# Decoder layer, self-attention: the value products of a group of 32 queries in one block

## The chip, the cores and the metric

One core of one Trainium2 chip runs the whole program. The metric is the device time of one execution in microseconds (us), as the median of several runs. Three runs of the kernel before took 609.51, 612.58 and 613.57 us.

## What is computed

The reference is one decoder layer in float32 over two batch rows of 512 tokens with 128 features: self-attention, cross-attention to 32 memory tokens and an expert layer, each followed by a residual and a layer norm. The change lies in the self-attention alone, cut here to what matters:

```
q, k, v = heads(x @ Wq + bq), heads(x @ Wk + bk), heads(x @ Wv + bv)   # 16 heads of 8
scores  = q k^T;   rel = q rel_key^T;   bias = rel at clip(j - i + 255, 0, 255)
attn    = softmax(where(j <= i, (scores + bias) * 8 ** -0.5, -inf))
out     = (attn @ v) @ Wo + bo
x       = layernorm(x + out)
```

It is causal: a query sees the keys up to its own place, so late queries have more work than early ones.

## The kernel before

**Groups and tiles.** The 512 queries of a batch row are cut into 16 groups of 32 (`GI = 32`, `G = 16`); with two rows there are 32 groups, numbered `gg`, and `g = gg % 16` is the place in the row. A group is four score tiles (`GT = 4`), each of 8 queries times 16 heads, which fill 128 partitions, against the `32 * (g + 1)` keys that the group sees. The keys come in `chunks(g)` chunks of 128: one chunk for g = 0 to 3, two for 4 to 7, three for 8 to 11, four for 12 to 15. The last chunk holds 32, 64, 96 or 128 keys in turn.

**What happens to a group.**
1. GpSimd builds `q_heads` and `q_pos` (lines 324 and 337).
2. TensorE makes score tile t in PSUM bank t (`scores_a`, lines 618 to 620).
3. VectorE takes the maximum of each row (`max_a`, line 946), ScalarE the exponential into `prob_a` and its row sum (`exp_a`, line 441).
4. TensorE transposes each chunk of `prob_a` (four transposes, line 559, called by `transposes_a`). Only banks 4 and 5 take the result, in turn, so the transposes of a chunk wait until the chunk two before has been copied out (`evacuated`).
5. The copy to `probT_a` is made by VectorE (line 1082, into it from bank 4) for a chunk with an even running number, by ScalarE (line 411, from bank 5) for an odd one. The running number of chunk 0 is even in all groups of two and of four chunks, and in the groups g = 8 and 10; it is odd in g = 9 and 11.
6. `pv_a` makes the value products. With chunk 0 comes a small matmul that spreads the reciprocals of the row sums to all partitions (line 653). Each chunk then has four matmuls of 32 columns (line 659), one to each quarter of the array's columns (`tile_position`), which add up over the chunks in bank 6.
7. VectorE takes the result out (`take_out`, lines 1033 to 1038).

**The order of the work** is written out by hand for each engine; nothing is scheduled. While group gg is transposed and multiplied, the scores of group gg + 1 are made. On TensorE one turn of the loop for a group of four chunks is: score tile 0 of gg + 1; the last chunk of the value products of gg - 1; then for t = 0 to 3: score tile t + 1 of the next group (for t up to 2), the transposes of chunk t of gg, and from t = 1 on the value products of chunk t - 1. The last chunk's products are left for the next turn. `pv_a` of chunk 0 waits for the copy of chunk 0, for the result of the group before to be taken out, and for the reciprocals.

On VectorE a turn has this order: the maxima of score tiles 0 and 1 of gg + 1, the reciprocals of gg (lines 952 and 954), `take_out(gg - 1)`, the copy of chunk 0 if it is even, the maximum of tile 2, the copy of chunk 1 if even, and so on. On ScalarE: the exponentials of tiles 0 and 1, the copy of chunk 0 if odd, the exponential of tile 2, the copy of chunk 1 if odd, and so on.

**Other work in the same loop.** At fixed groups the projections of the second batch row, the transposes of expert weights and of the context (before g = 9, 11 and 13 of row 0), the output projection of row 0 and its layer norms (lines 961 to 971, on VectorE, in row 1) and the first cross-attention projections stand between the turns. After the loop comes the cross-attention, whose value products (line 851) are four chunks times two halves of the array's columns in one block.

Of the kernel before, what the change touches and what calls it, by code (L numbers as in the profile page):

```python
# [27 lines left out]
P = 128  # L28
NB, S, E = 2, 512, 128
# [5 lines left out]
H, HD, REL = 16, 8, 256  # L35
QI = P // H
GI = 32
GT = GI // QI
G = S // GI
# [5 lines left out]
def chunks(g):  # L45

    return -(-GI * (g + 1) // P)


TR0 = [sum(chunks(k) for k in range(g)) for g in range(G + 1)]  # L50
NTR = TR0[G]
# [45 lines left out]
def decoder_layer(nc, x, ctx, wq, bq, wk, bk, wv, bv, wo, bo, rel, ln_g, ln_b, xwq, xwkv, xwm, xwo, xbo,  # L97
                  wg, we, be, out):
    with ExitStack() as stack:
        def sb(name, shape, dt=F32):  # L100
            return stack.enter_context(nc.sbuf_tensor(name, shape, dt))

        def sem(name):
            return stack.enter_context(nc.semaphore(name))
# [10 lines left out]
        spread = sb("spread", [P, H, HD])  # L115
# [25 lines left out]
        v_sb = [sb(f"v_sb{b}", [P, T, E]) for b in range(NB)]  # L141
# [5 lines left out]
        probT_a = sb("probT_a", [P, T, GT * P])  # L147
        o_masked = sb("o_masked", [P, GI, 4])
        o_sum = sb("o_sum", [P, GI])
        recip_pos = [sb(f"recip_pos{k}", [P, GT, QI]) for k in range(2)]  # L150
# [51 lines left out]
        bank = stack.enter_context(nc.psum_tensor("bank", [P, 8, 512], F32))  # L202
# [11 lines left out]
        pe_sa, v_maxa, a_expa, v_rca = sem("pe_scores_a"), sem("v_max_a"), sem("a_exp_a"), sem("v_recip_a")  # L214
        pe_tra, v_eva, a_eva, pe_pva, v_oa = sem("pe_transposed_a"), sem("v_evac_a"), sem("a_evac_a"), sem("pe_pv_a"), sem("v_out_a")
# [341 lines left out]
        def _(pe):  # L557
            def transpose_to(out, in_, k=P):
                return pe.transpose(out, in_, ident[0:k, 0:k])  # L559
# [8 lines left out]
            for c in range(REL // P):  # L568
                last = transpose_to(bank[0:HD, 0, c * P:(c + 1) * P], rel_sb[:, c, :])
            last.then_inc(pe_set, 1)  # L570

            def setup(n):

                if n == 0:
                    pe.wait_ge(ld_b, 16 * N_LOADS_B)
                    pe.wait_ge(v_prep, 6)
                else:
                    pe.wait_ge(a_set, n + 4)
                if n < 2:
                    for e in range(4):  # L580
                        last = transpose_to(bank[:, 7, e * E:(e + 1) * E], we_sb[:, 4 * n + e, :])
                else:
                    last = transpose_to(bank[:, 7, 0:NB * M], ctx_sb[:], NB * M)
                last.then_inc(pe_set, 1)

            def prep_x(b):
                pe.wait_ge(ld_x[b], 16)
                for t in range(T):
                    last = transpose_to(bank[:, 7, t * P:(t + 1) * P], x_sb[b][:, t, :])
                last.then_inc(pe_prep, 1)  # L590

            def prep(b, j, n):

                if j < 2:
                    pe.matmul(bank[:, n, :], wqkv[:, j, :], xT[:], start=True, stop=True).then_inc(pe_prep, 1)
                else:
                    for t in range(T):
                        last = pe.matmul(bank[:, n, t * E:(t + 1) * E], xT[:, t * P:(t + 1) * P], wqkv[:, 2, :],
                                         start=True, stop=True)
                    last.then_inc(pe_prep, 1)  # L600
# [22 lines left out]
            def evacuated(n):  # L623

                pe.wait_ge((v_eva, a_eva)[n % 2], n // 2 + 1)
# [14 lines left out]
                                        prob_a[gg % 2][:, t, c * P:c * P + rows_n])  # L640
                last.then_inc(pe_tra, 1)

            def pv_a(gg, c):
                b, g = gg // G, gg % G
                evacuated(b * NTR + TR0[g] + c)
                if c == 0 and gg > 0:
                    pe.wait_ge(v_oa, 3 * gg)
                if gg == G and c == 0:
                    pe.wait_ge(v_prep, 6)
                if c == 0:  # L650

                    pe.wait_ge(v_rca, 2 * (gg + 1))
                    pe.matmul(bank[:, 6, P:P + GI], spread[:].rearrange("p h d -> p (h d)"),
                              recip_pos[gg % 2][:].rearrange("p t i -> p (t i)"), start=True, stop=True)
                rows_n = min(P, GI * (g + 1) - P * c)
                for q in range(4):

                    moving = probT_a[0:rows_n, c, :].rearrange("p (i h) -> p i h", h=H)[:, :, 4 * q:4 * q + 4]
                    last = pe.matmul(bank[32 * q:32 * q + 32, 6, 0:P], v_sb[b][0:rows_n, c, 32 * q:32 * q + 32],  # L659
                                     moving, start=(c == 0), stop=(c == chunks(g) - 1),  # L660
                                     tile_position=(0, 32 * q))
                if c == chunks(g) - 1:
                    last.then_inc(pe_pva, 1)

            def wo_a(b):

                pe.wait_ge(v_oa, 3 * G * (b + 1))
                for t in range(T):
                    last = pe.matmul(bank[:, 7, t * E:(t + 1) * E], outT_a[b][:, t * P:(t + 1) * P], wo_sb[:],
                                     start=True, stop=True)  # L670
                last.then_inc(pe_wo, 1)

            def xn_transposes(b):
                pe.wait_ge(v_ln, LN * (2 * b + 2))
                for t in range(T):
                    last = transpose_to(bank[:, 7, t * P:(t + 1) * P], x1n[:, t, :])
                last.then_inc(pe_xn, 1)
# [68 lines left out]
            for gg in range(NB * G):  # L746
                if gg == PREP_1[0]:
                    prep_x(1)
                if gg == PREP_1[1]:
                    pe.wait_ge(v_prep, 4)  # L750
                    prep(1, 0, 7)
                if gg == PREP_1[2]:
                    pe.wait_ge(a_prep, 2)
                    prep(1, 1, 7)
                if gg == PREP_1[3]:
                    pe.wait_ge(v_prep, 5)
                    prep(1, 2, 7)
                if gg in SETUP:
                    setup(SETUP.index(gg))
                if gg == WO_0:  # L760
                    pe.wait_ge(a_set, 7)
                    wo_a(0)
                if gg == XN_0:
                    xn_transposes(0)
                if gg in PIECES_0:
                    if gg == PIECES_0[0]:
                        pe.wait_ge(a_xn, 1)
                    piece(0, PIECES_0.index(gg))
                if gg == Q_1:
                    piece(1, Q)  # L770
                if gg + 1 < NB * G:
                    scores_a(gg + 1, 0)
                if gg > 0:
                    pv_a(gg - 1, chunks((gg - 1) % G) - 1)
                for t in range(GT):
                    if gg + 1 < NB * G and t < GT - 1:
                        scores_a(gg + 1, t + 1)
                    if t < chunks(gg % G):
                        transposes_a(gg, t)
                    if gg == NB * G - 1 and t == 0:  # L780
                        scores_b(0)
                    if 1 <= t < chunks(gg % G):
                        pv_a(gg, t - 1)
            pv_a(NB * G - 1, chunks(G - 1) - 1)


            def wo_b(pairs, tiles):
# [89 lines left out]
            for b in range(NB):  # L877
                pe.wait_ge(v_ln, (len(LNS) - 1 + b) * LN)
                for t in range(T):
                    last = transpose_to(bank[:, X2T_BANKS[b], t * P:(t + 1) * P], x2[:, b * T + t, :])  # L880
                last.then_inc(pe_m, 1)
                pe.wait_ge(a_m, b + 1)
                for t in range(b * T, (b + 1) * T):
                    last = pe.matmul(bank[:, 4, t * NE:(t + 1) * NE], x2T[:, t * P:(t + 1) * P], wg_sb[:],
                                     start=True, stop=True)
# [6 lines left out]
            for t in range(TT - 1):  # L892
                pe.matmul(bank[:, 5, (t + 1) * NE:TT * NE], ones_bf[:],
                          chosen_bf[:, t:t + 1, :].broadcast_to([P, TT - 1 - t, NE]),
                          start=(t == 0), stop=False, skip_group_check=True)
            pe.matmul(bank[:, 5, 0:TT * NE], before[:], chosen_bf[:].rearrange("p t e -> p (t e)"),
                      start=False, stop=True, skip_group_check=True).then_inc(pe_m, 1)
# [3 lines left out]
            for t in range(TT):  # L901
                last = transpose_to(bank[0:NE, 4 + t // 4, (t % 4) * P:(t % 4 + 1) * P], coef[:, t, :])
# [3 lines left out]
            for t in range(TT):  # L906
                last = pe.matmul(bank[:, 4 + t // 4, (t % 4) * P:(t % 4 + 1) * P], coefT[:, t * P:(t + 1) * P],
                                 be_sb[:], start=True, stop=True)
# [335 lines left out]
```

## Time and profile before

| | |
|---|---|
| median of three runs | 612.58 us (609.51 to 613.57) |
| the profiled execution's own time | 612.91 us |
| its span, from the first to the last instruction | 611.0 us |
| TensorE matmuls (PE) | busy 557.2 us, 91% of the span |
| TensorE weight loads (PEld) | busy 427.0 us, 70% |
| VectorE (DVE) | busy 346.4 us, 57% |
| ScalarE (ACT) | busy 282.5 us, 46% |
| GpSimd (POOL) | busy 205.8 us, 34% |
| mean granted TensorE clock | 0.978 of full speed |

How to read it: a busy share is an average over the span; the groups of the self-attention lie between about 30 and 264 us of it, the cross-attention follows. The ends of matmuls are modelled and overlap the next one, so the distance between the starts of successive weight loads tells better what a step of TensorE takes.

### The profile page before, as it was taken

To read this page: it belongs to the slowest core of one execution; us is meant where nothing else is said; L and a number is where in the kernel's file an instruction comes from. 1 tells how busy PE (TensorE), PEld (TensorE's weight loads), DVE (VectorE), ACT (ScalarE), POOL (GpSimd) and SP (SyncE) were. 2 spreads that over 40 slices of the span, in tenths; PEclk is the share of its full clock that TensorE was granted. 3 is DMA by queue.
4 is the path that set the end of the run, shared out by engine and by line. 5 is a ranking of instruction groups with operands and counts; after the bars stand their busy time and mean duration, and the time that the engine had idled before them with its cause. 6 is when DMAs were issued, how large, how long until landed. Compare 5 with 4: busy or idle time off the path is not lost.

```text
span 611.0 us, 11921 instructions
## 1 busy us (share of the span) xinstructions
PE 557.2 (91%) x4727; PEld 427.0 (70%) x4727; DVE 346.4 (57%) x975; ACT 282.5 (46%) x777; POOL 205.8 (34%) x256
## 2 busy tenths in 40 slices
PE   5579999999889999988999999999999999999893
PEld 2567777777766677656777777778777777778641
DVE  2234544554855544568666566663766656664267
ACT  2233334434444444344555655554465565554132
POOL 4415333214532332024324334332332433323134
PEclk9997999999999999988999999999999999999978
DMA  3765530000000000000000000000000000000001
GB/s 96 88 76 108 73 52 2 1 1 2 1 1 1 2 10 10 1 0 19 4 16 18 19 19 19 16 5 18 19 3 16 18 19 19 2 1 1 1 0 35
DMA packets 19416, 12.41 MB, mean 20 GB/s; under 512 B 2585, under 2 KB 18146, under 8 KB 19362
## 3 DMA queue, kind: packets, MB, share of 16 engines
q1 hardware_dynamic: 18962, 11.52, 10.5%
q8 instruction: 37, 0.61, 0.4%
q10 hardware_dynamic: 400, 0.15, 0.1%
q14 instruction: 17, 0.14, 0.1%
HBM read 10.47 MB, written 1.05 MB: 19 GB/s over the span
## 4 chain that ended last, share of the span: by engine, by line
PE 68%; DVE 20%; DMA 5%; issue 2%; ACT 2%; SPq 1%; POOL 1%; POOLq 0%; DVEq 0%; ACTq 0%
PE bank L559 12%; PE bank L851 10%; PE bank L619 6%; PE bank L728 6%; PE bank L620 5%; DMA q_rep<-q_scratch 4%; PE bank L659 4%; PE bank L848 4%; DVE probT_b L1095 3%; PE bank L618 3%; PE bank L711 3%; DVE stat_a L946 2%; PE bank L688 2%; DVE probT_a L1082 2%; PE bank L873 2%
## 5 line engine op out<-in xcount | busy, mean ns | idle before, releaser
L353 POOL TENSOR_SCALAR prob_b<-prob_b,stat_b 128x544 f32<-128x544 f32 x128 | 90.6, 721 | 194.3 <-DVE stat_b L1027 194.2
L441 ACT ACTIVATE prob_a<-bank,stat_a 128x32 f32<-128x32 f32 (+15 forms) x128 | 62.3, 487 | 147.0 <-DVE stat_a L946 146.9
L458 ACT ACTIVATE prob_b<-bank,stat_b 128x544 f32<-128x544 f32 x128 | 90.3, 710 | 77.9 <-DVE stat_b L1021 77.9
L946 DVE TENSOR_REDUCE stat_a<-bank 128x1 f32<-128x32 f32 (+15 forms) x128 | 55.3, 438 | 112.7 <-PE bank L620 112.3
L1021 DVE TENSOR_REDUCE stat_b<-bank 128x1 f32<-128x544 f32 x128 | 86.8, 720 | 16.9 <-PE bank L728 16.6
L1095 DVE COPY probT_b<-bank 128x512 f32<-128x512 f32 x64 | 44.3, 692 | 83.5 <-PE bank L559 83.5
L619 PE MATMUL bank<-kT,q_heads 128*128 128x288 f32 (+11 forms) x256 | 77.6, 388 | 14.1 <-POOL q_pos L337 13.6
L559 PE MATMUL bank<-ident,prob_b 128*128 128x128 f32 (+1 forms) x576 | 79.0, 283 | 0.2 <-ACT outT_b L411 0.2
L324 POOL TENSOR_TENSOR q_heads<-qT,head_mask 128x512 f32<-128x512 f32 x32 | 33.7, 1054 | 129.4 <-PE bank L620 127.3
L620 PE MATMUL bank<-toep,q_pos 128*128 128x288 f32 (+11 forms) x256 | 73.8, 373 | 0.0
L851 PE MATMUL bank<-probT_b,v_pair 128*64 128x128 f32 x1024 | 70.2, 279 | 0.0
L559 PEld LDWEIGHTS bank<-ident,prob_b 128*128 128x128 f32 (+1 forms) x576 | 61.6, 140 | 11.8 <-issue 10.7
L619 PEld LDWEIGHTS bank<-kT,q_heads 128*128 128x128 f32 x256 | 45.0, 211 | 21.7 <-issue 13.7
L851 PEld LDWEIGHTS bank<-probT_b,v_pair 128*64 128x64 f32 x1024 | 54.6, 136 | 7.7
L411 ACT ACTIVATE probT_b<-bank 128x512 f32<-128x512 f32 x64 | 38.3, 599 | 46.1 <-PE bank L559 46.1
L620 PEld LDWEIGHTS bank<-toep,q_pos 128*128 128x128 f32 x256 | 50.3, 212 | 5.8
L559 PE MATMUL bank<-ident,prob_a 128*128 128x128 f32 (+3 forms) x320 | 50.4, 282 | 0.0
L337 POOL TENSOR_TENSOR q_pos<-q_rep,head_mask 64x512 f32<-64x512 f32 x32 | 42.5, 1327 | 20.2 <-DMA q_rep<-q_scratch 18.9
L559 PEld LDWEIGHTS bank<-ident,prob_a 128*128 128x128 f32 (+3 forms) x320 | 38.8, 137 | 9.5 <-issue 2.0
L728 PE MATMUL bank<-k_high,q_high 64*128 64x272 f32 x256 | 44.0, 341 | 0.4 <-ACT prob_b L458 0.4
L728 PE MATMUL bank<-k_low,q_high 64*128 64x272 f32 x256 | 37.3, 288 | 0.0
L728 PE MATMUL bank<-k_high,q_low 64*128 64x272 f32 x256 | 37.2, 287 | 0.0
(161 smaller groups left out, 823.7 us busy)
## 6 DMA issues: line engine op xcount, KB each, us to landing
q_rep<-q_scratch SPq DMA_DIRECT2D x8, 256.0 KB
w_pair<-in_L_xattn_Wkv SPq DMA_DIRECT2D x32, 64.0 KB, 2.1
q_rep<-q_scratch SPq DMA_DIRECT2D x8, 192.0 KB
w_pair<-in_L_xattn_Wq SPq DMA_DIRECT2D x16, 64.0 KB, 1.9
w_pair<-in_L_xattn_Wm SPq DMA_DIRECT2D x16, 64.0 KB, 2.0
x_sb<-in_x SPq DMA_DIRECT2D x2, 256.0 KB, 3.4
q_rep<-q_scratch SPq DMA_DIRECT2D x8, 64.0 KB
xwo_sb<-in_L_xattn_Wo SPq DMA_DIRECT2D x1, 512.0 KB
```

The lines of the kernel that those rows point to most:

```text
L337: pool.tensor_tensor(q_pos[k][0:n].rearrange("p (t i) h -> p t i h", i=QI), rep, pick, ALU.mult).then_inc(g_build, 1)
L353: pool.tensor_scalar(row, row, stat_b[:, u % 2, 2, h:h + 1], 1.0, ALU.mult, ALU.mult).then_inc(g_nb, 1)
L441: act.activation(prob_a[gg % 2][:, t, 0:n], bank[:, t, 0:n], ACT.Exp, bias=stat_a[:, 0, gg % 2, t:t + 1], scale=1.0, accum_out=stat_a[:, 1 ...
L458: act.activation(prob_b[u % 2][:, h, :].rearrange("p (c n) -> p c n", c=2), bank[:, 2 * h:2 * h + 2, 0:KH], ACT.Exp, bias=stat_b[:, u % 2, ...
L559: return pe.transpose(out, in_, ident[0:k, 0:k])
L619: pe.matmul(bank[:, t, near:n], q_heads[gg % 2][:, tile, :], kT[b][:, near:n], start=True, stop=False)
L620: pe.matmul(bank[:, t, near:n], q_pos[gg % 2][:, tile, :], toep[:, WIN - q0 + near:WIN - q0 + n], start=False, stop=True).then_inc(pe_sa, 1)
L728: last = pe.matmul(bank[:, 2 * h + c, 0:KH], q[k][OWN[h], tile], key[k][OWN[h], keys], start=(n == 0), stop=(n == 2))
L851: last = pe.matmul(bank[OWN[h], 6, 0:P], v_pair[k][:, c, OWN[h]], probT_b[h][:, c, :], start=False, stop=(c == T - 1), tile_position=(0, X ...
L946: dve.tensor_reduce(stat_a[:, 0, gg % 2, t:t + 1], bank[:, t, 0:GI * (gg % G + 1)], AX.X, ALU.max, negate=True).then_inc(v_maxa, 1)
L1021: dve.tensor_reduce(stat_b[:, u % 2, 0, h:h + 1], bank[:, 2 * h:2 * h + 2, 0:KH], AX.XY, ALU.max, negate=True).then_inc(v_maxb, 1)
L1095: dve.tensor_copy(probT_b[0][:], bank[:, 4, :].rearrange("p (c n) -> p c n", n=P)).then_inc(v_evb, 1)
```

## The change

The value products of a group are no longer made chunk by chunk. `pv_a` loses its argument `c` and makes the spreading matmul and all chunks one after the other; it is called once, in the next turn, where only the last chunk stood before (after score tile 0 of gg + 1). The waits for the copies stand before each chunk inside the block; the other waits and the matmul of line 653 stand at its head. For groups of one chunk the order of instructions stays as it was. VectorE's, ScalarE's and GpSimd's programs and the number of instructions are unchanged; nothing is added to a DMA queue.

```diff
-            def pv_a(gg, c):
+            def pv_a(gg):
                 b, g = gg // G, gg % G
-                evacuated(b * NTR + TR0[g] + c)
-                if c == 0 and gg > 0:
+                if gg > 0:
                     pe.wait_ge(v_oa, 3 * gg)
-                if gg == G and c == 0:
+                if gg == G:
                     pe.wait_ge(v_prep, 6)
-                if c == 0:
-                    pe.wait_ge(v_rca, 2 * (gg + 1))
-                    pe.matmul(bank[:, 6, P:P + GI], spread[:]...., recip_pos[gg % 2][:]...., start=True, stop=True)
-                rows_n = min(P, GI * (g + 1) - P * c)
-                for q in range(4):
-                    ...
-                if c == chunks(g) - 1:
-                    last.then_inc(pe_pva, 1)
+                pe.wait_ge(v_rca, 2 * (gg + 1))
+                pe.matmul(bank[:, 6, P:P + GI], spread[:]...., recip_pos[gg % 2][:]...., start=True, stop=True)
+                for c in range(chunks(g)):
+                    evacuated(b * NTR + TR0[g] + c)
+                    rows_n = min(P, GI * (g + 1) - P * c)
+                    for q in range(4):
+                        ...
+                last.then_inc(pe_pva, 1)
...
                 if gg > 0:
-                    pv_a(gg - 1, chunks((gg - 1) % G) - 1)
+                    pv_a(gg - 1)
                 for t in range(GT):
...
-                    if 1 <= t < chunks(gg % G):
-                        pv_a(gg, t - 1)
-            pv_a(NB * G - 1, chunks(G - 1) - 1)
+            pv_a(NB * G - 1)
```

## Rows read from the trace of the kernel before

**Rows 1.** Busy time by stretch: length, PE, PEld, DVE, ACT, POOL, clock, DMA share, GB/s.

```profile
115.00:153.00 38.00, 36.37 (x321) 27.16 (x319) 19.30 (x54) 15.71 (x48) 11.39 (x10) 1.00 0.00 1
```

**Rows 2.** Waits: engine, line, releaser: us in total, times, longest.

```profile
PEld bank L653 <- DVE probT_a L1082: 15.2, 20, 2.3
```

**Rows 3.** Timeline, weight loads, a four-chunk turn: start, us, instruction, count, [idle before, releaser].

```profile
124.81 0.60 PEld L559 LDWEIGHTS bank<-ident,prob_a 128*128 128x128 f32 x4
125.37 0.30 PEld L618 LDWEIGHTS bank<-kT,q_heads 128*128 128x128 f32 x2
...
126.52 0.59 PEld L559 LDWEIGHTS bank<-ident,prob_a 128*128 128x128 f32 x4
127.61 0.30 PEld L653 LDWEIGHTS bank<-recip_pos,spread 128*128 128x128 f32 x2 [0.50 <-DVE probT_a L1082]
127.95 0.16 PEld L659 LDWEIGHTS bank<-probT_a,v_sb 128*32 128x32 f32 x8
...
129.44 0.58 PEld L559 LDWEIGHTS bank<-ident,prob_a 128*128 128x128 f32 x4
130.19 0.16 PEld L659 LDWEIGHTS bank<-probT_a,v_sb 128*32 128x32 f32 x8 [0.17 <-issue]
130.55 0.36 PEld L559 LDWEIGHTS bank<-ident,prob_a 128*64 128x64 f32 x4 [0.20 <-issue]
131.17 0.16 PEld L659 LDWEIGHTS bank<-probT_a,v_sb 128*32 128x32 f32 x8 [0.26 <-DVE probT_a L1082]
131.53 0.30 PEld L618 LDWEIGHTS bank<-kT,q_heads 128*128 128x128 f32 x2 [0.20 <-issue]
...
133.08 0.15 PEld L659 LDWEIGHTS bank<-probT_a,v_sb 64*32 64x32 f32 x8 [0.39 <-issue]
133.43 0.30 PEld L618 LDWEIGHTS bank<-kT,q_heads 128*128 128x128 f32 x2 [0.20 <-issue]
...
134.63 0.14 PEld L559 LDWEIGHTS bank<-ident,prob_a 128*128 128x128 f32 x1
```

**Rows 4.** Timeline, same turn: the copies of chunks 0 and 1.

```profile
126.88 0.68 DVE L1082 COPY probT_a<-bank 128x512 f32<-128x512 f32 x1
...
128.81 0.59 ACT L411 ACTIVATE probT_a<-bank 128x512 f32<-128x512 f32 x1
```

**Rows 5.** Timeline, weight loads, one two-chunk turn (g = 5), and its chunk 1 copy.

```profile
61.08 0.55 PEld L559 LDWEIGHTS bank<-ident,prob_a 128*128 128x128 f32 x4
...
63.56 0.30 PEld L653 LDWEIGHTS bank<-recip_pos,spread 128*128 128x128 f32 x2 [0.77 <-DVE probT_a L1082]
...
64.28 0.58 ACT L411 ACTIVATE probT_a<-bank 64x512 f32<-64x512 f32 x1
...
66.07 0.15 PEld L659 LDWEIGHTS bank<-probT_a,v_sb 64*32 64x32 f32 x8 [0.33 <-issue]
...
67.18 0.14 PEld L559 LDWEIGHTS bank<-ident,prob_a 128*128 128x128 f32 x1
```

**Rows 6.** Timeline, weight loads, three-chunk turns: g = 10, then g = 11 (109.28).

```profile
101.00 0.30 PEld L653 LDWEIGHTS bank<-recip_pos,spread 128*128 128x128 f32 x2 [0.53 <-DVE probT_a L1082]
...
103.44 0.16 PEld L659 LDWEIGHTS bank<-probT_a,v_sb 128*32 128x32 f32 x8 [0.18 <-issue]
...
105.58 0.16 PEld L659 LDWEIGHTS bank<-probT_a,v_sb 96*32 96x32 f32 x8 [0.39 <-issue]
...
109.28 0.30 PEld L653 LDWEIGHTS bank<-recip_pos,spread 128*128 128x128 f32 x2
```

**Rows 7.** Timeline: one value block of the cross-attention, its weight loads.

```profile
403.92 0.85 PEld L851 LDWEIGHTS bank<-probT_b,v_pair 128*64 128x64 f32 x16
```

**Rows 8.** Timeline, matmuls of one chunk of value products.

```profile
130.19 0.43 PE L659 MATMUL bank<-probT_a,v_sb 128*32 128x128 f32 x8
```

**Rows 9.** Timeline, row 1, turn with a layer norm on VectorE.

```profile
168.40 0.30 PEld L653 LDWEIGHTS bank<-recip_pos,spread 128*128 128x128 f32 x2 [2.34 <-DVE probT_a L1082]
...
170.06 0.36 DVE L946 TENSOR_REDUCE stat_a<-bank 128x1 f32<-128x192 f32 x1 [1.44 <-PE bank L620]
```

More of the change, by code:

```diff
@@ L641, in transposes_a @@
                 last.then_inc(pe_tra, 1)
-            def pv_a(gg, c):
+            def pv_a(gg):
                 b, g = gg // G, gg % G
-                evacuated(b * NTR + TR0[g] + c)
-                if c == 0 and gg > 0:
+                if gg > 0:
                     pe.wait_ge(v_oa, 3 * gg)
-                if gg == G and c == 0:
+                if gg == G:
                     pe.wait_ge(v_prep, 6)
-                if c == 0:
-                    pe.wait_ge(v_rca, 2 * (gg + 1))
-                    pe.matmul(bank[:, 6, P:P + GI], spread[:].rearrange("p h d -> p (h d)"),
-                              recip_pos[gg % 2][:].rearrange("p t i -> p (t i)"), start=True, stop=True)
-                rows_n = min(P, GI * (g + 1) - P * c)
-                for q in range(4):
[L658 to L661, printed above, removed]
-                if c == chunks(g) - 1:
-                    last.then_inc(pe_pva, 1)
+                pe.wait_ge(v_rca, 2 * (gg + 1))
+                pe.matmul(bank[:, 6, P:P + GI], spread[:].rearrange("p h d -> p (h d)"),
+                          recip_pos[gg % 2][:].rearrange("p t i -> p (t i)"), start=True, stop=True)
+                for c in range(chunks(g)):
+                    evacuated(b * NTR + TR0[g] + c)
+                    rows_n = min(P, GI * (g + 1) - P * c)
+                    for q in range(4):
+                        moving = probT_a[0:rows_n, c, :].rearrange("p (i h) -> p i h", h=H)[:, :, 4 * q:4 * q + 4]
+                        last = pe.matmul(bank[32 * q:32 * q + 32, 6, 0:P], v_sb[b][0:rows_n, c, 32 * q:32 * q + 32],
+                                         moving, start=(c == 0), stop=(c == chunks(g) - 1),
+                                         tile_position=(0, 32 * q))
+                last.then_inc(pe_pva, 1)
             def wo_a(b):
```

## The prediction, made before the changed kernel was run

> **What bounds the kernel now.** I read the busy shares first, then the stretches, then who waits for whom, and last single turns of the loop, weight load by weight load. In a stretch of four-chunk turns PE is busy 36.4 of 38.0 us while DVE has 19.3, ACT 15.7 and POOL 11.4 [rows 1]: TensorE sets the pace, the others have slack, and the clock is full (1.00). But "busy" hides two kinds of loss on TensorE. One is a true wait: the matmul that opens a group's value products (line 653) waits for DVE's copy of chunk 0, 20 times, 15.2 us together as its weight load sees it [rows 2]. These are all groups of two or more chunks whose chunk 0 is DVE's: four of two, two of three, four of four chunks in each row of the batch. The other loss lies around the 32-column products themselves. Every time TensorE goes from full-width work to them and back its weight loads pause: 0.17 us when transposes stand before, 0.39 us when scores stand before, and 0.20 us on the way out [rows 3]. From the start of a chunk's products to the next weight load it is 0.36 us (131.17 to 131.53), of which the eight loads take 0.16.
>
> I follow the cost on TensorE as the distance between starts of weight loads. In the four-chunk turn that starts at 124.81 and ends at 134.63, 9.82 us, transposes take 0.56 (124.81 to 125.37), a score tile 1.15 to 1.20 (125.37 to 126.52, 133.43 to 134.63), line 653 takes 0.34 (127.61 to 127.95) [rows 3].
>
> **What the change removes and moves.** No instruction is added or taken away on any engine or DMA queue, so only places and waits count. Groups of one chunk keep their order. There remain 24 groups: eight of two, eight of three, eight of four chunks.
>
> *The wait of line 653* goes to a place behind all transposes of the group and one more score tile, when chunk 0 has long been copied. In the four-chunk turn the copy ends at 126.88 + 0.68, 2.75 us after the turn's start [rows 4], and line 653 will come after some 6 us. So 0.50 is gone in a four-chunk turn [rows 3], 0.77 in a two-chunk one [rows 5], 0.53 in an even three-chunk one [rows 6] and nothing in an odd one, which had no wait (109.28).
>
> *The switches.* In the block, line 653 is full-width and follows scores as line 653 now follows transposes, so one entry (inside its 0.34) and one exit (0.20) stay for a group. Removed are one entry of 0.33 to 0.39 for the last chunk, and one of 0.17 (four chunks: a second, 0.26, part of it a wait for a copy) for each chunk between [rows 3, 5, 6].
>
> *A chunk inside the block.* The trace before never shows two chunks of line 659 in a row. Below it is bounded by the eight loads alone, 0.16 us, above by the lone chunk with its way out, 0.36 [rows 3]. The nearest row is the cross-attention's block: four chunks times two halves of the columns, where 16 loads take 0.85 us, 0.21 for each chunk [rows 7]. It has the same number of streamed columns for each part of the array, so I take 0.22, that is 0.14 saved for each of the 48 chunks beyond a group's first.
> The row on a lone chunk shows eight loads done in 0.16 us [rows 3] while its matmuls last 0.43 [rows 8], so loads overlap running matmuls whose rows are the same. The Trainium skill, "TensorE: Matmul & The Clock Gate", Part 3, under "What overlaps and what doesn't", says the opposite for tiles like these: a weight load overlaps matmuls in flight only when the row group differs, and all tiles here have the same rows. By that rule each chunk in the block would wait for the one before, and by the row it does not; what that would do to the sum is the second rival below.
>
> *Last chunks of 32 or 64 keys.* They are listed with another tile shape (64*32 against 128*32, 133.08 [rows 3]). Inside the block that may be one more switch. No row shows it; it is 0 at the low end and one entry of 0.35 in all 18 groups with a partial chunk at the high end. I take one exit of 0.20 in the 12 groups whose last chunk has 32 or 64 keys: -2.4 us.
>
> **What is late next.** The value products stood between the transposes, and the copies went on under them. Without them the transposes of chunk 2 wait for the copy of chunk 0, and those of chunk 3 for that of chunk 1. In a four-chunk turn, counted from its start: transposes 0 at 0, of 1 at 0.56 + 1.15 = 1.71, of 2 at 3.42; the copy of chunk 0 is done at 2.75, so there is no wait. Transposes 3 could start at 3.98. The copy of chunk 1 is ScalarE's, behind the exponential of score tile 2, its maximum and DVE's copy of chunk 0; none of these moves, so it ends as now at 128.81 + 0.59, 4.59 [rows 4], and with the 0.05 that TensorE takes to follow a copy the transposes start at 4.64. New wait: 0.66. Chunks 2 and 3 are copied while score tile 0 (1.16) and line 653 run. In three-chunk turns nothing needs chunk 1 before the block, some 5.5 us in (three transposes of 0.56, three score tiles of at least 1.1, line 653); its copy follows the same chain, which takes 4.6 us in the longer turn. In the two-chunk turn the block is reached early: transposes, scores, transposes, two score tiles and line 653 (0.52 + 0.75 + 0.52 + 1.50 + 0.34; a score tile there is 67.18 - 66.07 - 0.36 = 0.75), then chunk 0, gives 3.85 for chunk 1, whose copy ends at 64.28 + 0.58, 3.78 after the start [rows 5]. That just fits; with the narrower tiles of the first turns it will not, and I take a wait of 0.1.
>
> Behind a waiting block stands score tile 1 of the next group, and behind that DVE's maximum, `take_out` and its next copy; the maximum of tile 1 comes after the block now as before, so DVE's order holds nothing new up. POOL builds a group ahead and is busy 11.4 of 38 us [rows 1]; SP's queue is not touched.
>
> **The sum**, by group:
> - two chunks: 0.77 + 0.33 + 0.14 - 0.1 = 1.14; eight of them, 9.1 us
> - three chunks, even: 0.53 + 0.18 + 0.39 + 2 x 0.14 = 1.38; odd: 0.85; four of each, 8.9 us
> - four chunks: 0.50 + 0.17 + 0.26 + 0.39 + 3 x 0.14 - 0.66 = 1.08; six of them, 6.5 us
> - the two groups that end a row have next score tiles of 32 keys, or the cross-attention, behind them, which cover less; the copies pace those turns. I take 0.4 for the first and 0 for the second
> - switches inside the block: -2.4 us
>
> Together 9.1 + 8.9 + 6.5 + 0.4 - 2.4 = 22.5 us. In row 1, where a layer norm stands on DVE, the wait of line 653 is up to 2.34 us and most of it will return as another wait, but DVE itself idles 1.44 us there for a score tile behind line 653 [rows 9]; that idle time goes, so I count such turns like the others. Against the profiled execution's own 612.9 us this gives 590.4. That execution lies 0.3 us above the median shown, so 590 stands for both.
>
> **Bounds.** In-block chunks at 0.16 or 0.36: +2.9 or -6.7 us. Tile shapes at nothing or at 0.35 in 18 groups: +2.4 or -3.9. New waits at nothing, +4.8. Hence about 584 to 600 for the forecast alone.
>
> **Rivals.**
> 1. *The waits come back.* Everything that DVE and ACT copy is paced by the same chain (maximum, reciprocals, `take_out`, copy, maximum, exponential, copy), and 15.2 us of waits on it [rows 2] may move to transposes and block in full. For it: the 0.66 above, and the turns with layer norms. Against it: in three-chunk turns the copies come early by the working above. Price: 22.5 - 15.2 = 7.3 us left, 606. Chance 0.09.
> 2. *Chunks in the block follow each other only when the one before has ended.* Then a chunk costs 0.43 [rows 8] in place of 0.22: 48 x 0.21 = 10 us less, 600. Against it: the cross-attention's block, 0.21 for each chunk [rows 7]. Chance 0.07.
> 3. *Slower: two banks for transposes are too few.* With nothing between them, transposes 2 and 3 (24 of them, in groups of three and four chunks) wait for the copy two before. It decides once each waits 22.5 / 24 = 0.94 us more than worked out above; at 1.5 us each, between the mean (15.2 / 20 = 0.76) and the longest (2.3) of the waits shown on this chain [rows 2], it is 36 - 22.5 = 13.5 us, 626. Against it: the copy of chunk 0 is 0.67 us early. Chance 0.04.
> 4. *It does nothing*: the pauses around the products are the matmuls' drain that scores would also meet, and the waits move. 613. Chance 0.05.
>
> **The numbers.** Forecast 590, chance 0.75. The range of 8 in 10 reaches from 584 to 602 and takes in the second rival. Within 1% (6.1 us, about what a measurement of this kernel can tell) lie the fourth rival and part of the first; faster by more than that: 0.87, same 0.09, slower 0.04.
>
> **What would show it.** After: line 653 without waits for line 1082; weight loads of line 659 in runs of 16, 24 and 32 with about 0.2 us for each chunk; one pause of 0.20 behind each block; a wait of about 0.7 us at line 559 in four-chunk turns, released by ACT's line 411; the turn at 9.82 us down to about 8.8, that at 6.10 to about 5. The prediction is wrong if line 559 or 659 waits more than 10 us in all, or if the cross-attention changes length.

## The result, and the profile after

The changed kernel took 590.78 us (median of six runs, 588.57 to 593.31) against 612.33 us (609.51 to 614.56) of the kernel before beside it: a ratio of 0.9646 with a 95% interval of 0.9612 to 0.9681. The forecast was 590, range 584 to 602. The profiled execution of after took 589.01 us, its span is 586.6 us. The six runs lie in two close sets, 588.57 to 589.01 and 592.55 to 593.31 us, with the median between them and the profiled execution in the lower one; what makes the two sets was not tried.

Where the 24.4 us between the two spans lie is best read turn by turn. DVE makes the reciprocals once in a turn (line 952 before, 948 after), so the distance between their starts is the length of a turn. Added up by the number of chunks of the group, in us:

```
                          before   after   gain   forecast
two chunks   (8 turns)     55.64   46.40   9.24   8.3
three chunks (8 turns)     68.95   61.83   7.12   8.1
four chunks  (7 turns)     59.77   54.01   5.76   6.1
one chunk    (4 turns)     16.85   16.59   0.26   0
turns 4 to 30             201.21  178.83  22.38   22.5
```

(The forecast has the 0.20 us for a switch inside the block taken off where it applies. The last turn, 31, runs into the cross-attention and is not in the table; it was forecast at nothing.) The rest of the 24.4 us is not counted as the change's: 1.5 us lie ahead of turn 4, where the order of work is the same (the last section shows how much that stretch varies), and 0.6 us behind the start of turn 31. The 0.26 us of the one-chunk turns come from gg = 18 (0.34 us shorter; gg = 19 is 0.09 longer). VectorE's copy of its only chunk is late; before, TensorE waited 0.73 us for it ahead of line 653, and now this wait stands behind that matmul, ahead of the products, with 0.29 us left.

The waits of TensorE for the copies, after, with one line for pauses that wait for nothing shown ("issue"), in the stretch from 46 to 240 us (engine, line, releaser: us in total, times, longest):

```profile
PEld bank L559 <- ACT probT_a L411: 6.5, 8, 2.1
PE bank L559 <- ACT probT_a L411: 4.6, 8, 1.8
...
PEld bank L658 <- issue: 1.8, 9, 0.2
PEld bank L658 <- ACT probT_a L411: 1.5, 3, 1.1
...
PEld bank L658 <- DVE probT_a L1078: 0.6, 2, 0.3
```

The spreading matmul, line 653 before and 650 after, is not in the list any more; it had 15.2 us [rows 2]. In its place the transposes (line 559) wait eight times for ScalarE's copy, once in each four-chunk group; the longest, 2.1 us, is in turn 31. The four-chunk turn that answers to [rows 3] shows where (weight loads: start, us, instruction, count, idle time before and its releaser):

```profile
115.42 0.60 PEld L559 LDWEIGHTS bank<-ident,prob_a 128*128 128x128 f32 x4
...
117.14 0.59 PEld L559 LDWEIGHTS bank<-ident,prob_a 128*128 128x128 f32 x4
...
118.84 0.58 PEld L559 LDWEIGHTS bank<-ident,prob_a 128*128 128x128 f32 x4
120.06 0.36 PEld L559 LDWEIGHTS bank<-ident,prob_a 128*64 128x64 f32 x4 [0.64 <-ACT probT_a L411]
120.42 0.30 PEld L618 LDWEIGHTS bank<-kT,q_heads 128*128 128x128 f32 x2
...
121.64 0.43 PEld L650 LDWEIGHTS bank<-recip_pos,spread 128*128 128x128 f32 x2
122.11 0.59 PEld L658 LDWEIGHTS bank<-probT_a,v_sb 128*32 128x32 f32 x24
122.91 0.15 PEld L658 LDWEIGHTS bank<-probT_a,v_sb 64*32 64x32 f32 x8 [0.20 <-issue]
123.26 0.30 PEld L618 LDWEIGHTS bank<-kT,q_heads 128*128 128x128 f32 x2 [0.20 <-issue]
...
124.47 0.59 PEld L559 LDWEIGHTS bank<-ident,prob_a 128*128 128x128 f32 x4
```

The turn went from 9.82 to 9.05 us (115.42 to 124.47). The new wait is 0.64 us where 0.66 was worked out. Three full chunks stand in one run of 24 loads in 0.59 us, then come a pause of 0.20 us to the other tile shape, and one of 0.20 on the way out. And the two-chunk turn that answers to [rows 5]:

```profile
58.57 0.55 PEld L559 LDWEIGHTS bank<-ident,prob_a 128*128 128x128 f32 x4
...
61.80 0.41 PEld L650 LDWEIGHTS bank<-recip_pos,spread 128*128 128x128 f32 x2
62.24 0.16 PEld L658 LDWEIGHTS bank<-probT_a,v_sb 128*32 128x32 f32 x8
62.60 0.15 PEld L658 LDWEIGHTS bank<-probT_a,v_sb 64*32 64x32 f32 x8 [0.20 <-ACT probT_a L411]
62.95 0.30 PEld L619 LDWEIGHTS bank<-kT,q_heads 128*128 128x128 f32 x2 [0.20 <-ACT prob_a L441]
...
63.71 0.57 PEld L559 LDWEIGHTS bank<-ident,prob_a 128*128 128x128 f32 x4
```

5.14 us in place of 6.10. The trace names ScalarE for the two pauses of 0.20 us, but they are as long as the pauses of the other turn, so I read them as the switches; for the first of them E2 below shows it.

### The profile page after: what moved, and what is told of

It is laid out like the page before. It is cut to its first block, busy times and chain, and to the rows that moved or that the text cites. A ratio compares the mean times of both kernels' runs of the same rounds, so it can differ in the third digit from the quotient of the medians.

```text
span 586.6 us, 11919 instructions
## 1 busy us (share of the span) xinstructions
PE 536.4 (91%) x4727; PEld 427.4 (73%) x4727; DVE 345.0 (59%) x975; ACT 280.7 (48%) x777; POOL 205.8 (35%) x256
## 4 chain that ended last, share of the span: by engine, by line
PE 70%; DVE 17%; DMA 5%; ACT 3%; issue 2%; SPq 1%; POOL 1%; POOLq 0%; DVEq 0%; ACTq 0%
PE bank L559 14%; PE bank L847 10%; PE bank L619 7%; PE bank L620 6%; PE bank L726 6%; DMA q_rep<-q_scratch 4%; PE bank L844 4%; PE bank L658 4%; DVE probT_b L1091 4%; PE bank L709 3%; PE bank L618 2%; PE bank L686 2%; DVE stat_a L942 2%; PE bank L869 2%; DVE k_low L998 2%
## 5 line engine op out<-in xcount | busy, mean ns | idle before, releaser
L619 PE MATMUL bank<-kT,q_heads 128*128 128x288 f32 (+11 forms) x256 | 76.8, 385 | 14.3 <-POOL q_pos L337 13.6
L559 PE MATMUL bank<-ident,prob_b 128*128 128x128 f32 (+1 forms) x576 | 77.4, 279 | 0.5 <-ACT outT_b L411 0.5
L559 PEld LDWEIGHTS bank<-ident,prob_b 128*128 128x128 f32 (+1 forms) x576 | 60.0, 137 | 12.1 <-issue 10.8
L337 POOL TENSOR_TENSOR q_pos<-q_rep,head_mask 64x512 f32<-64x512 f32 x32 | 42.5, 1327 | 18.6 <-DMA q_rep<-q_scratch 17.3
```

Source lines behind the costliest of these rows:

```text
L337: pool.tensor_tensor(q_pos[k][0:n].rearrange("p (t i) h -> p t i h", i=QI), rep, pick, ALU.mult).then_inc(g_build, 1)
L619: pe.matmul(bank[:, t, near:n], q_heads[gg % 2][:, tile, :], kT[b][:, near:n], start=True, stop=False)
```

## The experiments

The theory: 22 us come from two things, the wait of line 653 and the pauses that go with each change between full-width and 32-column work, less a new wait in the four-chunk turns. The rivals: the pauses belong to no switch; or the copies pace the loop and waits only move.

**E1. A full-width matmul between the chunks of a block** (changed kernel; the matmul writes an unused part of bank 6).

```diff
                 for c in range(chunks(g)):
                     evacuated(b * NTR + TR0[g] + c)
+                    if c > 0:
+                        pe.matmul(bank[:, 6, 2 * P:2 * P + GI], spread..., recip_pos[gg % 2]..., start=False, stop=True)
```

> The changed kernel with one small full-width matmul (spread times reciprocals, 32 columns, into an unused part of bank 6) set between each two chunks of a block, 48 in all; it changes no output. Theory (the pauses of 0.2 to 0.4 us are the price of going between full-width and 32-column work): each boundary then costs a lone chunk with its way out (0.36 us) and the matmul with the entry (0.34 us) in place of 0.22, that is +0.48 us; 48 of them, less 2.4 us for the twelve blocks that already switch tile shape inside, give about +20 us, near 611. Rival (the pauses are not tied to the switch, the matmul costs only its own two weight loads, 0.22 us): +10 us, near 601.

Measured: 611.91 us, ratio to the kernel before 0.9982 (0.995 to 1.0015): in the total nothing of the gain is left. That the two totals meet is chance: this kernel has 48 matmuls more than the one before and does without the wait of line 653. Turns 4 to 30 are 18.3 us longer than after's. A block of four chunks in its trace:

```profile
120.76 0.16 PEld L662 LDWEIGHTS bank<-probT_a,v_sb 128*32 128x32 f32 x8
121.12 0.30 PEld L655 LDWEIGHTS bank<-recip_pos,spread 128*128 128x128 f32 x2 [0.20 <-issue]
121.46 0.16 PEld L662 LDWEIGHTS bank<-probT_a,v_sb 128*32 128x32 f32 x8
121.81 0.30 PEld L655 LDWEIGHTS bank<-recip_pos,spread 128*128 128x128 f32 x2 [0.20 <-issue]
```

From chunk to chunk it is 0.70 us (120.76 to 121.46) where the block alone takes 0.22. Turns whose block had no switch inside are longer than after's by 0.47 us with one boundary between chunks (gg = 6), 0.95 with two (gg = 10) and 1.43 with three (gg = 14): 0.48 for each boundary, as worked out. Part of that is the added matmul's own time, which was not measured apart. The pairs of full-width loads of line 618, with no switch behind them, take 0.22 to 0.30 us from start to start, so an estimate leaves 0.18 to 0.26 us for the switches. In the block shown a pause of 0.20 us stands behind every chunk, where after's full chunks run on without one, and the first rival falls.

**E2. Full rows in the last chunk** (changed kernel).

```diff
-                    rows_n = min(P, GI * (g + 1) - P * c)
+                    rows_n = P                                # in pv_a alone
...
+            dve.memset(probT_a[:], 0.0).then_inc(z_set, 1)    # first instruction of VectorE; TensorE and ScalarE wait for it
```

> The changed kernel, but the value products of a partial last chunk run over all 128 rows instead of 32, 64 or 96; the rows beyond are zeros in the first batch row and left-over values in the second, so the second row's output is not the reference's. VectorE sets the buffer to zero at the very start. Theory (last chunks of 32 and 64 rows have another tile shape and cost one more pause of 0.20 us inside the block): twelve blocks, -2.4 us, near 588.5, and no pause inside any block. Rival (the pause there is the wait for the last chunk's copy): no change, 591.

Measured: 591.84 us (ratio to before 0.9641, 0.9595 to 0.9686), which cannot be told from 590.78. The trace tells more. The pause inside the block is gone:

```profile
126.19 0.43 PEld L653 LDWEIGHTS bank<-recip_pos,spread 128*128 128x128 f32 x2
126.66 0.81 PEld L661 LDWEIGHTS bank<-probT_a,v_sb 128*32 128x32 f32 x32
127.67 0.30 PEld L621 LDWEIGHTS bank<-kT,q_heads 128*128 128x128 f32 x2 [0.20 <-issue]
```

All 32 loads stand in one run, and eleven of the twelve turns forecast are 0.12 to 0.14 us shorter than after's (the twelfth, gg = 20, waits 1.12 us for a copy at that place in both), turns 4 to 30 together 1.45 us (177.38 for 178.83). So there is a switch between tile shapes, but at 0.13 us and not 0.20, and its 1.45 us do not show in the total: the runs spread from 587.21 to 592.36, and in the profiled one turn 4 starts 5.2 us later than after's, ahead of all these blocks.

**E3. VectorE and ScalarE exchanged for the copies, in the old order** (kernel before).

```diff
-                pe.wait_ge((v_eva, a_eva)[n % 2], n // 2 + 1)
+                pe.wait_ge((a_eva, v_eva)[n % 2], n // 2 + 1)
...                                                            # and the parities and banks of the two copies
```

> The kernel before, with VectorE and ScalarE exchanged for the copies of the transposed chunks (even numbers to ScalarE, odd ones to VectorE); the order on TensorE is the old one. It takes the wait of the spreading matmul for VectorE's copy away (20 groups) and leaves the pauses of the 32-column products. Theory (of the gain of 21.6 us some 11 to 13 come from that wait, the rest from the pauses): the wait of 15.2 us goes, and about 2 us of it appear in the four groups whose chunk 0 had an odd number, so about -12 us, near 600. Rival (the copies' chain paces the loop and the wait only moves): 612, no change. Rival (the wait was all of the gain): near 591.

Measured: 609.81 us, ratio 0.993 (0.9895 to 0.9965), only 3 us. Here my expectation failed: I had looked at chunk 0 alone. Two-chunk turns are 0.42 to 0.58 us shorter and even three-chunk ones 0.46 to 0.49, as the theory says. But odd three-chunk turns are 0.44 to 0.57 us longer: their chunk 0 is now VectorE's, and line 653 waits for it (first line below). Four-chunk turns are 0.23 to 0.35 longer, apart from those at the ends of the rows (gg = 15 is 0.58 shorter, gg = 30 0.08 longer): there the wait came back for ScalarE's copy of chunk 2, behind the exponential of tile 3 (last line).

```profile
108.21 0.30 PEld L653 LDWEIGHTS bank<-recip_pos,spread 128*128 128x128 f32 x2 [0.55 <-DVE probT_a L1082]
...
129.34 0.36 PEld L559 LDWEIGHTS bank<-ident,prob_a 128*64 128x64 f32 x4 [0.20 <-issue]
130.64 0.16 PEld L659 LDWEIGHTS bank<-probT_a,v_sb 128*32 128x32 f32 x8 [0.94 <-ACT probT_a L411]
```

So in the old order an engine exchange does move waits; it was no clean test.

**E5. Every copy in time, in the old order** (kernel before; ScalarE copies chunks 0 and 3, VectorE 1 and 2).

```diff
+BY_ACT = [c in (0, 3) for b in range(2) for g in range(G) for c in range(chunks(g))]
+COPIED = [sum(a == BY_ACT[n] for a in BY_ACT[:n + 1]) for n in range(2 * NTR)]
-                pe.wait_ge((v_eva, a_eva)[n % 2], n // 2 + 1)
+                pe.wait_ge((v_eva, a_eva)[BY_ACT[n]], COPIED[n])
...                                                            # and the conditions and banks of the two copies
```

> The kernel before, old order on TensorE, but ScalarE copies chunks 0 and 3 of every group and VectorE chunks 1 and 2. The exchange of the engines tried first only moved waits in the four-chunk turns (0.94 us for ScalarE's copy of chunk 2) and made new ones in the odd three-chunk groups (0.5 us); here each copy should be in time, so that only the pauses around the 32-column products are left of the losses. Theory (about 10 us of waits, the rest of 21.6 us in pauses): two-chunk turns 0.5 us shorter, even three-chunk turns 0.47, odd ones unchanged, four-chunk turns 0.5; together about -10 us, near 602, and no wait of line 653 or 659 for a copy over 0.3 us apart from the turns with layer norms. Rival (waits only move): 609 to 612. Rival (waits are all of it): near 591.

Measured: 605.07 us, ratio 0.9861 (0.982 to 0.9902), 8.4 us, where about 10 were expected. Turns 4 to 30 take 192.51 us, 8.70 less than before: two-chunk turns 0.45 to 0.58 less outside the layer norms, even three-chunk ones 0.46 to 0.49, odd ones 0 to 0.01, four-chunk ones 0.35 to 0.41 and 0.58 in gg = 15. Turn 20, with a layer norm, is 0.36 us longer. The waits left, from 55 to 250 us, and a four-chunk turn, with its pauses all in place:

```profile
PEld bank L655 <- ACT probT_a L413: 3.9, 7, 1.9
PEld bank L661 <- DVE probT_a L1084: 1.8, 7, 0.3
PEld bank L661 <- ACT probT_a L413: 0.5, 1, 0.5
```

```profile
124.13 0.30 PEld L655 LDWEIGHTS bank<-recip_pos,spread 128*128 128x128 f32 x2
...
126.71 0.16 PEld L661 LDWEIGHTS bank<-probT_a,v_sb 128*32 128x32 f32 x8 [0.17 <-issue]
...
129.60 0.15 PEld L661 LDWEIGHTS bank<-probT_a,v_sb 64*32 64x32 f32 x8 [0.39 <-issue]
```

The wait before line 655 (653 before) is gone in this turn, and of the 3.9 us left of it 2.9 stand in turns 20, 21 and 23, at the layer norms; the other four waits are 0.2 to 0.3 us each. The 0.5 us at line 661 is at the end of the last row. Waits are real, and worth 8 to 9 us; they are not all of it.

**E4 and E8. The same two exchanges in the changed kernel.**

> The changed kernel with the same exchange of the copying engines. The new wait of 0.64 us before the transposes of chunk 3 stands behind ScalarE's copy of chunk 1, which stands behind an exponential, a maximum and VectorE's copy of chunk 0. With the exchange ScalarE copies chunk 0 early, and VectorE chunk 1 right after its maximum. Theory: that wait (6.5 us in all) goes, near 585. Rival (VectorE's copy of chunk 1 is late too, behind take_out): no change, 591.

> The changed kernel with ScalarE copying chunks 0 and 3 and VectorE chunks 1 and 2 of every group. Theory: the same as with the engines exchanged, since there no copy was waited for in the ordinary turns any more; near 584.5. If TensorE alone sets the turns, all turns agree with those of the exchanged engines within 0.05 us. Rival (some of the gain of the exchange came from balancing VectorE and ScalarE): it differs by over 2 us.

Measured: 584.42 us for E4 (ratio 0.9534, 0.9489 to 0.9579) and 584.26 us for E8 (0.951, 0.947 to 0.955), against 0.9646 of the change. Turns 4 to 30 take 173.89 and 173.68 us, 5 us less than after's; two- and three-chunk turns outside the layer norms agree with after's within 0.01 us, ordinary four-chunk turns are 0.59 to 0.60 shorter, and gg = 20 and 21 by 0.77 and 0.26. Of the 5 us, 3.6 (E4) and 3.8 (E8) lie in four-chunk turns, 1.0 in turns 20 and 21, and 0.3 in one-chunk turns. In E4's four-chunk turn the transposes of chunks 2 and 3 now follow each other, eight loads in one run:

```profile
117.60 0.99 PEld L559 LDWEIGHTS bank<-ident,prob_a 128*128 128x128 f32 x8
118.59 0.30 PEld L618 LDWEIGHTS bank<-kT,q_heads 128*128 128x128 f32 x2
```

The new wait is most of what the change gave back, and either exchange returns it. E4 and E8 agree within 0.01 us in all turns from 4 to 30 but one (gg = 14, E8 0.22 us shorter), and their totals within 0.2 us. That fits a TensorE that alone sets the turns where no copy is late.

**E6. `take_out` later** (changed kernel; on VectorE it moves from behind the reciprocals to behind the maximum of score tile 2).

```diff
-                    if t == 0 and gg > 0:
+                    if t == 1 and gg > 0:                      # and behind the copy of its chunk
                         take_out(gg - 1)
```

> The changed kernel with VectorE's take_out moved from behind the reciprocals to behind the maximum of score tile 2; copying engines as in the changed kernel. With the block in the next turn nothing needs take_out early. Theory (the wait of 0.64 us before the transposes of chunk 3 is the chain maximum, reciprocals, take_out, copy, maximum, exponential, copy): 0.75 us less on that chain, so the wait goes as it did with the engines exchanged, -5 us, near 585.5. Rival (the exchange helped because ScalarE's copy left the chain, not because the chain was too long; take_out fills a gap): no change, 591.

Measured: 588.90 us (ratio 0.9604, 0.9563 to 0.9644). Turns 4 to 30 take 176.40 us, 2.4 less than after's and not 5; in the total it cannot be told from the change. The mechanism held: four-chunk turns are 0.50 to 0.68 us shorter (gg = 30 apart), and of the wait at line 559 0.12 to 0.14 us are left. But I had not looked at the one-chunk turns, where the block follows soon: turns 16 and 18 are 0.72 and 0.54 longer, and line 650 waits for the result to be taken out (from 53 to 228 us).

```profile
PEld bank L650 <- DVE outT_a L1034: 2.5, 4, 0.9
```

**E7. Score tile 0 ahead of the last transposes** (changed kernel, four-chunk turns).

```diff
-                if gg + 1 < NB * G:
+                if gg + 1 < NB * G and not (gg > 0 and chunks((gg - 1) % G) == 4):
                     scores_a(gg + 1, 0)
...
+                    if t == 3 and chunks(gg % G) == 4 and gg + 2 < NB * G:
+                        scores_a(gg + 2, 0)
                     if t < chunks(gg % G):
                         transposes_a(gg, t)
```

> The changed kernel with, in turns of four chunks, score tile 0 of the group after next put ahead of the transposes of chunk 3 instead of behind them; all other engines unchanged. Theory: 1.16 us of work that is ready fills the wait of 0.64 us; 7 turns, about -4 us, near 586.5, and the block's last chunk must not wait more than 0.2 us for ScalarE's copy of chunk 3. Rival (the wait moves on to the block, whose last copy is now late): no change, 591.

Measured: 585.86 us (ratio 0.9548, 0.9508 to 0.9588). Turns 4 to 30 take 175.57 us, 3.26 less, with 0.59 to 0.60 in ordinary four-chunk turns and 0.45 in turns 14 and 15. No copy is hurried here; TensorE has other work while it would wait. In its turn line 650 stands behind transposes, 0.35 us ahead of the products and not 0.47. In exchange the transposes of chunk 3 stand behind a score tile and take 0.57 us, where E4's, behind other transposes, take 0.43 (0.99 less 0.56); E7's ordinary four-chunk turns are as long as E4's:

```profile
123.70 0.57 PEld L559 LDWEIGHTS bank<-ident,prob_a 128*64 128x64 f32 x4
124.27 0.30 PEld L650 LDWEIGHTS bank<-recip_pos,spread 128*128 128x128 f32 x2
124.62 0.59 PEld L658 LDWEIGHTS bank<-probT_a,v_sb 128*32 128x32 f32 x24
```

**The gain in parts**, from turns 4 to 30: copies made early in the old order, 8.7 us (201.21 to 192.51, E5). The block on top of that, 18.8 us (192.51 to 173.68, E8). Less the new waits that the change has, 5.2 us (178.83 less 173.68). Together 22.3, the 22.38 of the table. Of the 18.8, turns 20 to 23 (two chunks, with layer norms on VectorE) have 5.2 us, the same turns of row 0 without them 1.6 (25.50 to 23.85); the difference of 3.6 us is put down to waits that E5 left at the layer norms, an argument from this comparison and not a test. So pauses are worth about 15 us, waits about 12, and 5 came back. The pauses can also be counted. Those of the weight loads that wait for nothing shown, in E5 (55 to 248 us) and then in E8 (55 to 229 us):

```profile
PEld bank L661 <- issue: 10.3, 35, 0.5
PEld bank L620 <- issue: 7.9, 39, 0.2
...
PEld bank L621 <- issue: 3.7, 15, 0.7
PEld bank L561 <- issue: 2.0, 10, 0.2
```

```profile
PEld bank L620 <- issue: 4.8, 23, 0.2
PEld bank L621 <- issue: 3.0, 11, 0.7
PEld bank L660 <- issue: 2.2, 11, 0.2
...
PEld bank L561 <- issue: 0.2, 1, 0.2
```

That is 23.9 us in 99 pauses and 10.2 in 46 (lines 661 and 660 are the products, 561 the transposes, the others scores): 13.7 us less with the same copying engines, by order alone.

## Why the prediction was right, point by point

- **The wait of line 653.** Gone, as forecast; E5 puts 8.7 us on the late copies in the old order, and by the comparison above about 3.6 more lie in the layer-norm turns. One reading of the list was off: of the 20 waits one, 0.73 us, belongs to group 18, which has one chunk, and group 31 has none. The sum was made turn by turn and does not use the count.
- **A chunk inside the block.** 122.11 to 122.91 is 0.80 us for three chunks with a pause of 0.20 behind them: 2 x 0.22 + 0.36, the figures taken. The second rival, chunks that wait for each other, does not occur: 24 loads run on in 0.59 us, where three chunks of 0.43 [rows 8] one after the other would need 1.29, and 32 in 0.81 (E2). The rule that it stood beside (the Trainium skill, "TensorE: Matmul & The Clock Gate", Part 3, "What overlaps and what doesn't") is not borne out here: the loads of the next chunk overlap matmuls in flight although the rows are the same.
- **The switches.** Right in kind (E1: 0.48 us for each extra pair with its matmul, as summed; 13.7 us of pauses fewer from E5 to E8), but one term was mis-sized. I let line 653 cost 0.34 us in its new place, as behind transposes. Behind a full score tile it is 0.47 (121.64 to 122.11) and in two-chunk turns 0.44 (61.80 to 62.24): its second weight load comes later, 0.43 long in all in place of 0.30. It is 0.08 to 0.13 us more in 19 of the groups 4 to 30, about 2.4 us of gain less than forecast. E7, where it follows transposes, has 0.35, but there the transposes pay for standing behind the score tile.
- **Last chunks of another shape.** There is a switch, at 0.13 us (E2), not 0.20; 1.45 us in place of 2.4.
- **The new wait.** 0.64 us at the place and with the releaser forecast, and E4, E6, E7 and E8 each take it away, or all but 0.14 of it (E6), in another way. The 0.1 us taken for two-chunk turns did not come outside the layer norms. The third rival (slower) would have needed 0.94 us more at 24 transposes; outside the layer norms and the ends of rows the four-chunk turns show it once each.
- **Layer-norm turns.** I counted them like the others. Turns 20 to 23 gained 5.41 us, the same turns of row 0 3.82. That, the cheaper switch of tile shape (1.45 for 2.4) and the 0.1 us in two-chunk turns that did not come offset the mis-sized entry and smaller misses. So the total, 22.4 for 22.5, is closer than its terms, and that is luck.
- **The first and fourth rivals.** Waits did move, but 5 us and not 15; and the pauses went with the switches, not into the scores.
- **The signs of being wrong.** Neither came: line 559 waits 6.5 us for ScalarE and line 658 under 4 in all, and what follows the start of turn 31, the cross-attention with it, takes 354.1 us for 354.7 before.

E4 and E8 beat both kernels: with the copies early, 584.3 us, about 1% under the change.

## What to carry to other kernels

Work that uses part of an array's columns between full-width work costs a pause each time it is entered and left, here about 0.3 us for a pair (15 us for the 45 pairs fewer in turns 4 to 30), which no list of waits on other engines shows; read it from the distances between weight loads and gather such work in one block. What is moved also covered something: look for which wait it hid (here the copy two chunks back) and fill that place, or shorten the chain behind the copy. A test that exchanges engines may only move a wait; look at each kind of turn before trusting its total.

## What the runs showed that was not expected

Ahead of turn 4 TensorE waits for a transfer by way of GpSimd (up to 60 us GpSimd's line 337 waits for `q_rep` twice, 18.9 us before and 17.3 after, and line 619 waits for GpSimd, 13.6 us in both), and the kernels differ there though the work is the same. The reciprocals of turn 4 start at 55.10 us before and 53.64 after, at 52.99 in E4 and 57.33 in E7, and at 58.85 in E2, which also clears a buffer. The mean granted clock there differs too. The stretch from 20 to 60 us, before and then after (length; PE, PEld, DVE, ACT, POOL busy; clock; DMA share; GB/s):

```profile
20.00:60.00 40.00, 33.48 (x182) 28.95 (x182) 13.80 (x51) 13.04 (x52) 16.71 (x15) 0.91 0.65 92
```

```profile
20.00:60.00 40.00, 35.25 (x203) 31.27 (x204) 15.24 (x57) 14.00 (x56) 17.02 (x15) 0.66 0.65 93
```

A lower mean (0.91 to 0.66, between 1.2 and 2.4 GHz) goes with an earlier turn 4 here, so between these two TensorE's clock does not decide this stretch.
